# Grouped-query attention: the two score products of a batch issued back to back, before both score banks are read

### Which function is being tuned?

```python
def _L2_xattn_ref(q, k, v, Wq, Wk, Wv, Wfc, bfc):      # q: layer-normed x; k = v = ctx
    qh = (q @ Wq.T).reshape(N, S_, 32, 8).transpose(0, 2, 1, 3)
    kh = (k @ Wk.T).reshape(N, S_, 8, 8).transpose(0, 2, 1, 3)
    vh = (v @ Wv.T).reshape(N, S_, 8, 8).transpose(0, 2, 1, 3)
    kh = jnp.repeat(kh, 4, axis=1)
    vh = jnp.repeat(vh, 4, axis=1)
    score = jnp.einsum('bhqd,bhkd->bhqk', qh, kh) / math.sqrt(8)
    attn = jax.nn.softmax(score, axis=-1)
    out = jnp.einsum('bhqk,bhkd->bhqd', attn, vh)
    return out.transpose(0, 2, 1, 3).reshape(N, S_, 256) @ Wfc.T + bfc
x = x + jnp.tanh(g_xattn[2]) * _L2_xattn_ref(_layernorm(x), ctx_2048, ctx_2048, ...)
```

### Which lines change?

TensorE issues both products of a batch in one go, at even steps only, as soon as VectorE has read both units of the batch before; before, each product was issued at its own step, as soon as the unit that had used its bank was read. Only the second product signals `score`, so the semaphore now counts batches: VectorE waits for its batch's count at both units, and GpSimd's wait before it overwrites a key block is rescaled.

```diff
--- before.py
+++ after.py
@@ -2747,7 +2747,7 @@
                     for b in range(QB):
                         pool.wait_ge(s.kT, h + 1)
                         if not isinstance(h, int) or h:
-                            pool.wait_ge(s.score, (h * QB + b - QB + 1) * PAIRS)
+                            pool.wait_ge(s.score, h * QB + b - QB + 1)
                         pool.tensor_tensor(kblk[:, b], kT[:, b, :].unsqueeze(1).to_broadcast(n), in_group.unsqueeze(2).to_broadcast(n),
                                            ALU.mult).then_inc(s.kblk, 1)
                 keys(0)
@@ -2841,7 +2841,7 @@
                     if inside(i, x, UNITS):
                         U = i * ROUND + x
                         got = SOFT[x % 2][:, :].rearrange("p (g k) -> p g k", g=GROUPS)
-                        dve.wait_ge(s.score, U + 1)
+                        dve.wait_ge(s.score, nth(i, x, BATCH_U) + 1)
                         dve.tensor_reduce(top[:, x % 2, :], got, AX.X, ALU.max).then_inc(s.top, 1)
                         dve.wait_ge(s.top, U + 1)
                         if not isinstance(i, int) or x >= 2:
@@ -2915,16 +2915,18 @@
             tensor_stages = (tensor_context, tensor_tokens, tensor_keys, tensor_queries)
 
             def tensor_scores(pe, i, x):
-                slot, pair = x // PAIRS % SLOTS, x % PAIRS
+
+                slot = x // PAIRS % SLOTS
                 if x % PART == 0:
                     hold(pe, s.qT, nth(i, x, PART) + 1)
-                if pair == 0:
-                    hold(pe, s.kblk, nth(i, x, BATCH_U) + 1)
+                hold(pe, s.kblk, nth(i, x, BATCH_U) + 1)
                 if not isinstance(i, int) or x >= 2:
-                    hold(pe, s.shifted, i * ROUND + x - 1)
-                rows = slice(pair * GD, (pair + 1) * GD)
-                pe.matmul(SOFT[x % 2][:, :], qT[rows, slot, :], kblk[rows, slot % QB].rearrange("p g k -> p (g k)"),
-                          start=True, stop=True).then_inc(s.score, 1)
+                    hold(pe, s.shifted, i * ROUND + x)
+                for pair in range(PAIRS):
+                    rows = slice(pair * GD, (pair + 1) * GD)
+                    mm = pe.matmul(SOFT[pair][:, :], qT[rows, slot, :], kblk[rows, slot % QB].rearrange("p g k -> p (g k)"),
+                                   start=True, stop=True)
+                mm.then_inc(s.score, 1)
 
             def tensor(pe):
                 pe.wait_ge(s.fold, 2 * DC)
@@ -2942,11 +2944,10 @@
                 pe.wait_ge(weight.ready, was.ready + 2 * DC + 4)
                 for stage in (tensor_context, tensor_keys, tensor_tokens, tensor_queries):
                     stage(pe, 0, 0)
-                for x in range(2):
-                    tensor_scores(pe, 0, x)
+                tensor_scores(pe, 0, 0)
 
                 def step(i, x):
-                    if inside(i, x + 2, UNITS):
+                    if x % 2 == 0 and inside(i, x + 2, UNITS):
                         tensor_scores(pe, i, x + 2)
                     if inside(i, x, UNITS):
                         hold(pe, s.exp, i * ROUND + x + 1)
```

### Where does the old version spend its time?

One profiled execution on the slowest core, in us unless ns is written; L12 is line 12 of the kernel. 1 busy time (PEld: TensorE's weight loads), 2 busy tenths in 40 slices (PEclk: granted clock), 3 DMA queues, 4 the chain that ended last, 5 costly groups with the idle time before them and its releaser, 6 DMA issues.

```text
span 1310.4 us, 21252 instructions
## 1 busy us (share of the span) xinstructions
PE 1047.3 (80%) x6294; PEld 770.0 (59%) x6294; DVE 827.8 (63%) x2042; ACT 603.6 (46%) x1263; POOL 349.1 (27%) x412
## 2 busy tenths in 40 slices
PE   3748899829998758882899999878999999986376
PEld 2437689727776435442455555457888888873254
DVE  7846558755666768887355545557445455476985
ACT  3454267714442668981345545433333333232474
POOL 3086724450000137752222112021111110115300
PEclk9968999959999879995699999979999999996599
DMA  6943567572000212224000000000000003100001
GB/s 204 174 131 109 167 205 211 187 225 84 18 10 1 74 23 66 76 63 148 9 9 10 16 0 0 25 25 25 25 26 24 19 5 96 64 3 14 0 18 49
DMA packets 81982, 86.29 MB, mean 66 GB/s; under 512 B 12075, under 2 KB 75326, under 8 KB 81902
## 3 DMA queue, kind: packets, MB, share of 16 engines
q1 hardware_dynamic: 75374, 68.23, 18.1%
q0 software_dynamic: 6528, 17.04, 4.0%
HBM read 60.39 MB, written 24.85 MB: 65 GB/s over the span
## 4 chain that ended last, share of the span: by engine, by line
PE 54%; DVE 14%; POOL 10%; issue 8%; ACT 8%; DMA 4%; DVEq 1%; SPq 0%; ACTq 0%; POOLq 0%
PE bank L935 13%; PE bank L956 6%; PE bank L2926 5%; PE bank L2954 3%; PE bank L1882 2%; POOL f_outputs L2352 2%; POOL f_got L2344 2%; DVE ln_stat L216 2%; POOL f_sorted L1583 2%; PE bank L1908 2%; PE bank L2963 2%; POOL ln_rstd L242 2%; PE bank L2986 1%; ACT tern L2376 1%; DMA f_back<-f_outputs 1%
## 5 line engine op out<-in xcount | busy, mean ns | idle before, releaser
L935 PE MATMUL bank<-xhi,whi 128*128 128x512 f32 x256 | 102.2, 399 | 6.3 <-PE bank L956 3.4
L935 PE MATMUL bank<-xlo,whi 128*128 128x512 f32 x256 | 101.1, 395 | 0.0
L935 PE MATMUL bank<-xhi,wlo 128*128 128x512 f32 x256 | 101.0, 394 | 0.0
L876 DVE TENSOR_TENSOR work<-work,bank 128x512 f32<-128x512 f32 x64 | 44.0, 687 | 78.5 <-PE bank L935 77.7
L854 ACT ACTIVATE ahi<-work 128x512 fp32r<-128x512 f32 x64 | 40.5, 632 | 109.9 <-DVE work L876 109.9
L822 POOL TENSOR_TENSOR wlo<-raw,whi 128x1536 fp32r<-128x1536 f32 x8 | 28.1, 3506 | 224.2 <-ACT whi L836 224.2
L956 PE MATMUL bank<-whi,ahi 128*128 128x256 f32 x256 | 73.4, 287 | 10.9 <-DVE alo L878 10.9
L851 ACT ACTIVATE work<-bank 128x512 f32<-128x512 f32 x64 | 38.2, 597 | 88.8 <-PE bank L935 88.6
L2926 PE MATMUL bank<-work 64*128 64x512 f32 x128 | 74.1, 677 | 4.6 <-DVE work L2849 3.2
L878 DVE TENSOR_TENSOR alo<-work,ahi 128x512 fp32r<-128x512 f32 x64 | 48.3, 754 | 44.7 <-ACT ahi L854 44.7
L2751 POOL TENSOR_TENSOR work<-work 128x512 f32<-128x512 f32 x32 | 33.4, 1066 | 148.8 <-ACT work L2778 124.2
(11 more groups left out here) (513 smaller groups left out, 3034.5 us busy)
## 6 DMA issues: line engine op xcount, KB each, us to landing
f_got<-f_sorted SPq DMA_DIRECT2D x39, 129.0 KB, 2.8
f_sorted<-clear_row SPq DMA_DIRECT2D x1, 4992.0 KB, 24.2
f_back<-f_outputs SPq DMA_DIRECT2D x18, 256.0 KB, 2.9
raw<-in_L_ffn_w SPq DMA_DIRECT2D x24, 176.0 KB
tern_raw<-in_L_ffn_gate_w SPq DMA_DIRECT2D x8, 512.0 KB, 4.4
tern_raw<-in_L_ffn_up_w SPq DMA_DIRECT2D x8, 512.0 KB, 5.1
tern_raw<-in_L_ffn_down_w SPq DMA_DIRECT2D x8, 512.0 KB, 5.4
ctx_in<-in_ctx SPq DMA_DIRECT2D x32, 128.0 KB, 2.7
```

What stands on the lines that cost most here:

```text
L876: dve.tensor_tensor(act32[0:m, u % 2, :], silu[0:m, u % 2, :], bank[2 + u % 2][0:m, :], ALU.mult).then_inc(s.hid, 1)
L935: mm = pe.matmul(bank[2 * mat + u % 2][0:m, :], up_w(w, slot, mat, c, q), x[:, c, cols], start=j == 0, stop=j == 3 * DC - 1)
```

### What were the times without the change?

| | before |
|---|---|
| median of 3 runs (lowest to highest) | 1315.6 us (1312.64 to 1316.81) |
| the profiled execution | 1312.12 us, span 1310.4 us |
| TensorE busy, whole span | 1047.3 us (80%) |
| VectorE busy, whole span | 827.8 us (63%) |
| window 629.7 to 841 us (the fifth sublayer's 64 units): TensorE busy | 199.60 of 211.30 us |
| same window: VectorE, ScalarE busy | 112.30, 102.76 us |
| same window: granted TensorE clock | 0.96 of full |
| VectorE, mean of one maximum (L2845) and one subtraction (L2849), 650 to 835 us | 680 and 692 ns |

### Faster or slower?

The kernel now needs 3.8% more time.

The changed kernel takes 1365.6 us (median of 10 runs, 1354.9 to 1372.6), the kernel before 1313.7 us (10 runs, 1310.5 to 1316.8): a ratio of 1.0385, with a 95% interval of 1.0354 to 1.0417, so 3.5 to 4.2% slower, some 50 us. The profiled execution has a span of 1360.3 us, 50 us above the 1310.4 us of before.

The account below looks back on a forecast made before the run. The prediction took TensorE's order of work to bound the attention stage, busy nearly throughout. It summed 1315.6 + 61 (pauses) - 29 (overlap) = 1348 us, between 1325 and 1378 us, with a chance of 0.86 for slower.

Parts of the forecast that it names:

- Two units in different halves of the rows overlap: Score products of a batch, back to back, take about 1.2 us instead of 2.1: 29 us back over 32 batches.
- Pauses of 2.3, 0, 3.2 and 2.1 us in eight units, 61 us: TensorE idle before score pairs, waiting for VectorE to read both banks: 7.7 us per eight units, eight times, 61 us.
- The sum, +32 us, 1348 us: Whole kernel: 1315.6 us plus 61 us of pauses minus 29 us of overlap gives 1348 us.
- the prediction's upper end, 1378 us: Top of the predicted range; without any overlap of the halves the kernel would take about 1377 us.
- The strongest way to the other side: Pair fully overlaps, 1.05 us (34 us back), less than half of 61 us shows: near 1308 us; faster had chance 0.09.

### Why the prediction came out on the right side, with one term missing

The kernel got slower, 1313.7 to 1365.6 us, because TensorE may issue a batch's two score products only after VectorE has read both score banks. The double buffering of the scores (one bank refilled while the other is read) is gone, and in three of four batches TensorE pauses for 2.1 to 3.3 us until VectorE's second subtraction ends. In the attention stage these pauses rose from 3.2 to 58.7 us. The wait put alone into the kernel before, with the products at their old places, made it 1425.5 us, and 1367.2 us once the pauses were filled with idle turns (transposes of a constant that nobody reads), which kept the clock of the stage at 0.94. So the wait costs some 52 us at a nearly full clock, putting the products side by side some 5 us, their overlap gives 32 us back, and the slower clock that the pauses bring costs 25 us more: 50 us, against 52 us between the medians.

- **Two units in different halves of the rows overlap.** The prediction put a pair at 1.2 us instead of 2.1, 29 us back, as an estimate from an earlier sublayer, where eight half-row passes took 0.74 us and eight full-row ones 1.05. The estimate doesn't follow from that ratio: 2.1 x 0.74 / 1.05 is 1.5 us, which gives back 20 us. The overlap is complete: four passes in 1.13 us, where two took 1.12. Both products put into the same rows took 1.98 us; with the pauses filled in both kernels, that cost 31.8 us (1340.6 to 1372.4). So the mechanism was right, and the size came out near by luck. The Trainium skill (TensorE: Matmul & The Clock Gate, Part 3 on packing small matmuls) says that matmuls in distinct row groups run concurrently; this trace agrees, with the 1.13 us.
- **Pauses of 2.3, 0, 3.2 and 2.1 us in eight units, 61 us.** The prediction's four pauses add up to 7.6 us and not the 7.7 it states, which changes nothing. The trace has 2.26, none, 3.30 and 2.10 us in a round, and 55.5 us more in all than before. So the count was right: it set VectorE's work from the pair's end to its second subtraction against TensorE's own work in that loop. Moving only VectorE's reciprocal and its product (0.5 us) behind the second subtraction brought the changed kernel to 1330.1 us and the pauses to 33.6 us, so that chain does set them.
- **The sum, +32 us, 1348 us.** Measured +52 us. The failed step is a term put at nothing without a reason: the sum took for granted that TensorE's clock would stay where it was. The granted clock in the stage was 0.96 before and 0.83 after. Behind a pause of 3.3 us the pair took 2.08 us instead of 1.13, four turns 1.11 instead of 0.66, at a granted clock of 0.50, the 1.2 GHz level; over some 11 us with the next pair it was 0.65, a mixture of 1.2 and 2.4 GHz. With 45 turns per eight units put into the pauses, more work for TensorE, the clock was 0.97 and the kernel took 1340.6 us, 25 us less. With that term the sum is 32 + 25 = 57 us, against 52 measured. That the measured time still lay below the prediction's upper end, 1378 us, is luck: that end stood for a pair without any overlap (1377 us), not for a slower clock. The Trainium skill (TensorE: Matmul & The Clock Gate, Part 1 on the clock gate) says that activity releases TensorE's clock and that it falls to 1.2 GHz when the engine idles. This case agrees: with the pauses filled the granted clock in the stage rose from 0.83 to 0.97.
- **The strongest way to the other side, 1308 us, by a fully overlapping pair and less than half of the pauses showing.** The first half came, the second didn't: 55.5 of 61 us showed.

The 5 us between 57 and 52 are mostly two sizes: the pauses were 55.5 us and not 61, the overlap gave 32 us and not 29. With the measured terms the sum is 55.5 - 32 + 25 = 48.5 us, against 49 us in the stage and 52 us between the medians. A version with four score banks, which would keep the overlap and the double buffering, wasn't tried; the stage already uses all eight PSUM banks. Why the clock fell to just this level stays open (below).

### What carries over to other kernels?

Making two matmuls adjacent so that they overlap ties their buffers' release together: count the loop from the pair's end, through everything that the reading engine does before its last read, to the next pair, and compare it with what TensorE has to do meanwhile. Here 32 us of overlap were bought with 55 us of pauses. Then ask what the pauses do to TensorE's clock, since work behind them can get dearer: here 25 us more.

### What of the hardware was not expected

- The clock cost can exceed the pauses, and the longest pause doesn't tell it. The wait alone had shorter pauses (up to 2.1 us in a round, 45.6 us in all) than the changed kernel (3.3 us, 58.7 us) but a clock of 0.69 against 0.83, and filling its pauses took 58 us off, against 25 us there. Two score products in the same rows, with pauses like the changed kernel's (up to 3.3 us, 53.7 us in all), also ran at 0.69; there, filling took 65 us off (1437.3 to 1372.4). What in the pattern of work sets it isn't settled by these runs.
- Idle turns are cheap: 20 of them took 2.35 us, inside a pause of 3.3 us, and the kernel with 45 of them in each eight units is 25 us faster than without.
